# Combine weights by DMA instead of a TensorE product, first tokens routed in the last piece, new slots

## The chip, the cores and the metric

One NeuronCore of a Trainium2 chip runs the whole kernel, in one launch. The metric is device time in microseconds, the median of several runs. Engines are named as in the profile: PE (TensorE) with its weight loads PEld, DVE (VectorE), ACT (ScalarE), POOL (GpSimd), SP (the queue that issues all DMAs of this kernel).

## The reference, cut to what matters

```python
h = layernorm(x) * (1 + ca) + sa
x = x + ga * mamba2(h)                     # 64 heads of 64, state 128, chunks of 128 tokens
h = layernorm(x) * (1 + cb) + sb           # (4096, 256)
probs = softmax(h @ gate_weight.T)         # 32 experts
...                                        # top 8, cut at a cumulated share of 0.8, renormalised
combine = sum(one_hot(top_idx, 32) * rw[..., None], axis=1)
for e in range(32):                        # inner size 96 each, 3072 together
    g, u = split(h @ w_gu[e].T, 2)
    out += ((silu(g) * u) @ w_d[e].T) * combine[:, e:e+1]
x = x + gb * out
```

x has 4 x 1024 tokens of 256 channels, in float32.

## The kernel before, in words

The kernel has two stages, one after the other. All five engines have programs written out by hand, with semaphores between them, so the order of the work is the order in each program.

**First stage (mixer).** It runs over 8 pieces of 512 tokens (`sc`), in each over 8 groups of 512 inner channels (`k` counts the 64 groups), in each over 4 chunks of 128 tokens (`n` counts the 256 chunks; `u`, 0 to 31, is the chunk's place in its piece). Beside its chunks, each engine does small steps for the next piece (layer norm, B, C, dt, their cumulated sums) in *slots*: a table in `slot`, `slot_end` or `taken` says at which `u` which step is done. All products of a slot go through one PSUM bank, `bs` (bank 3), which the chunks use as well. The last piece has no next piece, so its slots are mostly empty. Lines that matter: L454 to L456 (x and z projections in three products), L575 (chunk output), L612 (output projection), L621 (sums of squares), L1293 (convolution on DVE), L1154 (B and C convolution, a slot step), L1692 (squares summed on POOL).

**Between the stages.** SP asks for the expert weights (`wgu_raw`, four loads at L410; `wd_raw`, L411). After the last piece's norm and residual, DVE sets `first_done` (L1378). ACT waits for it and rounds the weights to their high parts (L1061, L1062), POOL subtracts for the low parts (L1778 gate and up, L1779 down), eight of 24 tiles ahead (`AHEAD = 8`). SP loads the first tokens (L417), and DVE, POOL, PE and ACT route them (L1396 to L1495, with products at L758, L763 and L768).

**Second stage (experts).** It runs over 16 groups of 256 tokens (`g`), in each over 24 tiles of 128 inner channels (`m`). For one tile PE does six products for the gate and six for the up part (L774, L775, L776, each two of three), the combine product of L813, and six for the down part of tile m - 2:

```python
pe.wait_ge(ff_hid, g * FT + m)
pe.matmul(bank[4][:, 0:TOK], esel[:, m, :], comb_t[:, r, :], start=True, stop=True).then_inc(cb_mm, 1)
```

`esel` holds zeros and ones; the product spreads each expert's combine weight over the 128 channels of the tile, in PSUM bank 4. The weights are held as three bfloat16 parts (`route_parts` on DVE). DVE multiplies the hidden tile with the up part (L1514) and then with bank 4 (L1517), ACT rounds the result (L1069), POOL takes the low part (L1787), and PE's down product follows. Meanwhile the next group is routed, at fixed `m` (`ROUTE_PE`, `ROUTE_EXP`). SP stores a group's output and loads the tokens after the next one (L425, L427). The 16 groups run as eight pairs; the six pairs in the middle are a hardware loop (`Fori`).

Of the kernel before, what the change touches and what calls it, by code (L numbers as in the profile page):

```python
# [6 lines left out]
ALU = mybir.AluOpType  # L7
ACT = mybir.ActivationFunctionType
AX = mybir.AxisListType
# [40 lines left out]
DVE_STEPS = ["st0", "st1", "st2", "st3", "ag0", "ag1", "ag2", "ag3", "ve", "raw", "abs", "edge", "zz", "b0", "b1", "b2",  # L50
             "den", "rec", "c0", "c1", "c2", "gram", "dt", "da", "floor", "r", "lg1", "pa2"]
# [6 lines left out]
def adaln_mamba_moe(nc, x, w_in, conv_w, conv_b, a_row, d_col, dt_bias, norm_w, w_out, gate_t, wgu, wd, c_t, wmod,  # L58
                    ident, ident_bf, tril, neg_mask, head_sel, pair_sel, expert_sel, keep, out):
    ctx = ExitStack()  # L60
    with ctx:
# [14 lines left out]

        ident_sb = sb("ident_sb", [P, P])
# [14 lines left out]

        wx_raw = sb("wx_raw", [P, KD, GT * P])
# [7 lines left out]
        h32 = sb("h32", [P, KD, SUP])  # L101
        x_ln = sb("x_ln", [P, CH, DM])
        wbc = sb("wbc", [P, KD, 2 * NSTATE + HEADS])
        raw_bc = sb("raw_bc", [P, 2, HALO + SUP])
        b_t = sb("b_t", [P, SUP])
# [7 lines left out]
        d_a = sb("d_a", [P, CH * HEADS])  # L113
        cs = sb("cs", [P, CH * HEADS])
        cs_hi = sb("cs_hi", [P, CH * HEADS], BF16)
        cs_r = sb("cs_r", [P, CH * HEADS])
        cs_mid = sb("cs_mid", [P, CH * HEADS], BF16)
# [4 lines left out]
        stats = sb("stats", [P, CH, 6])  # L122
        mv = sb("mv", [P, CH, 2])
        veps = sb("veps", [P, CH])
        rstd = sb("rstd", [P, CH])

        x_t = sb("x_t", [P, 2, GT, SUP])
        z_t = sb("z_t", [P, 2, GT, SUP])
        c_tt = sb("c_tt", [P, 2, SUP])
        state = sb("state", [P, DI])  # L130
        wout = sb("wout", [P, 2, GT, DM])
        dtx = sb("dtx", [P, 2, GT * P])
# [9 lines left out]
        x_res = sb("x_res", [P, CH, DM])  # L142
# [20 lines left out]
        head8 = sb("head8", [GP, GH], BF16)  # L163
        gtmp = dtx_dec[:, :, :].rearrange("p r n -> p (r n)").rearrange("p (b d) -> p b d", b=BATCH)
# [15 lines left out]
        esel = sb("esel", [PARTS * EXPERTS, FT, P], BF16)  # L180
        x2 = sb("x2", [P, 2, TT, DM])
        x2_hat = sb("x2_hat", [P, TT, DM])
        x2_out = sb("x2_out", [P, TT, DM])
        h2 = sb("h2", [P, KD, TOK])
        h2_hi = sb("h2_hi", [P, 2, KD, TOK], F32R)
        h2_lo = sb("h2_lo", [P, 2, KD, TOK], F32R)
# [3 lines left out]
        comb_t = sb("comb_t", [PARTS * EXPERTS, 2, TOK], BF16)  # L190
        small_parts = [TT * 6, TT * 2, TT, TT, TT * EXPERTS, TT, TT * EXPERTS, TT, TT, TT * 40, TT * TOPK, TT,
                       TT * TOPK, TT * TOPK, TT * TOPK, TT * TOPK, TT * TOPK, TT * 40,
                       TT * EXPERTS, TT * EXPERTS, TT, TT, TT * EXPERTS, TT * PARTS * EXPERTS]
        small = sb("small", [P, sum(small_parts)])
        small_at = [sum(small_parts[:i]) for i in range(len(small_parts))]
        (st2, mv2, ve2, rs2, lg, mx1, ex, sm1, rc1, pb, top, s8, cu0, cu1, act8, am1, tr8, rep, ms, kept, sm2,
         rc2, comb, pt) = [small[:, at:at + w] for at, w in zip(small_at, small_parts)]
        cbh = sb("cbh", [P, TT * EXPERTS], BF16)[:, :]
        cbm = sb("cbm", [P, TT * EXPERTS], BF16)[:, :]
        cbr = sb("cbr", [P, TT * EXPERTS])[:, :]  # L200

        def names(text):
            return [sem(n) for n in text.split()]
# [49 lines left out]
        def _(sp):  # L253
# [115 lines left out]
            for k in range(NIT):  # L369
                sc, g = divmod(k, NGRP)  # L370
                for c in range(CH):
# [17 lines left out]
                    if u == 12 and sc + 2 < NSUP:  # L389
                        load_xln(sc + 2)  # L390
# [1531 lines left out]
```

## Time and profile before

| | us |
|---|---|
| Median of 3 runs (lowest, highest) | 3387.14 (3385.35, 3388.99) |
| The profiled execution's own time | 3390.66 |
| Its span in the trace | 3388.8 |
| Mean granted TensorE clock | 0.977 of full speed |
| Busy share of the span: PE, DVE, ACT, POOL | 93%, 69%, 54%, 56% |

An engine's busy time counts its computing instructions alone. Matmuls are pipelined and overlap in the records, so the distance from one start to the next is the price of a matmul, not its duration. In a timeline, "[t <-X]" says that the engine sat idle for t before the instruction and that X released it.

### The profile page before, as it was taken

What the parts mean: (1) busy time and instruction counts of PE and PEld (TensorE: products, weight loads), DVE (VectorE), ACT (ScalarE), POOL (GpSimd) and SP (SyncE); (2) the same over time, 40 slices, a digit from 0 to 9 for tenths busy, and PEclk for the clock granted to TensorE, in tenths of its full rate; (3) what the DMA queues carried; (4) which work ended last, traced back from release to release, by engine and by line L of the source; (5) the groups of instructions that cost most, each with busy time, mean ns of one, the idle gap of its engine ahead of it and who ended that gap; (6) DMA issues with size and microseconds to landing.
All of it is one profiled execution on the core that took longest, in us unless ns stands there. A gap on an engine that the chain in (4) does not pass through costs nothing.

```text
span 3388.8 us, 61209 instructions
## 1 busy us (share of the span) xinstructions
PE 3137.3 (93%) x20928; PEld 2608.6 (77%) x21120; DVE 2347.9 (69%) x5097; ACT 1830.4 (54%) x3156; POOL 1886.3 (56%) x1820
## 2 busy tenths in 40 slices
PE   5889998999999899999999999999499999999999
PEld 3666776777777677677777767777499999999999
DVE  4667777777877877778777787777465555555554
ACT  3656665666666666666666666665343333333332
POOL 2667665676666567676566767666643333233333
PEclk7999999999999999999999999999799999999999
DMA  2223222322222232222223222322300000000000
GB/s 81 77 76 88 83 72 69 93 74 80 71 89 81 66 90 76 69 87 83 73 74 93 71 67 81 90 77 75 127 8 14 8 8 14 8 14 8 10 12 7
DMA packets 204374, 206.99 MB, mean 61 GB/s; under 512 B 21760, under 2 KB 160704, under 8 KB 203296
## 3 DMA queue, kind: packets, MB, share of 16 engines
q1 hardware_dynamic: 204064, 202.95, 20.1%
q8 instruction: 184, 3.01, 0.4%
q14 instruction: 126, 1.03, 0.1%
HBM read 187.69 MB, written 15.20 MB: 60 GB/s over the span
## 4 chain that ended last, share of the span: by engine, by line
PE 66%; DVE 18%; issue 7%; POOL 5%; ACT 3%; SPq 0%; DMA 0%; DVEq 0%; another core or an unknown queue 0%; ACTq 0%; POOLq 0%
PE bank L612 7%; PE bank L454 7%; PE bank L774 6%; PE bank L775 6%; PE bank L776 6%; PE bank L456 6%; PE bank L455 6%; PE bank L575 5%; DVE x_t L1293 5%; PE bank L595 4%; PE bank L556 3%; PE bank L526 2%; PE bank L540 2%; PE bank L813 1%; DVE state L1265 1%
## 5 line engine op out<-in xcount | busy, mean ns | idle before, releaser
L1293 DVE SCALAR_TENSOR_TENSOR x_t<-bank,cw,x_t 128x509 f32<-128x509 f32 (+2 forms) x768 | 572.0, 745 | 134.6 <-ACT x_t L932 115.6
L1787 POOL TENSOR_TENSOR hid_lo<-hid,hid_hi 128x256 fp32r<-128x256 f32 x384 | 284.4, 741 | 637.4 <-ACT hid_hi L1069 637.4
L1676 POOL TENSOR_TENSOR z_t<-z_t,x_t 128x512 f32<-128x512 f32 x256 | 332.8, 1300 | 537.8 <-DVE x_t L1276 537.4
L612 PE MATMUL bank<-wout,z_t 128*128 128x256 f32 x2048 | 490.6, 383 | 9.1 <-POOL z_t L1676 9.1
L1079 ACT ACTIVATE hid<-bank 128x256 f32<-128x256 f32 x384 | 147.5, 384 | 595.2 <-PE bank L776 595.0
L612 PEld LDWEIGHTS bank<-wout,z_t 128*128 128x128 f32 x2048 | 387.6, 192 | 99.9 <-issue 32.2
L774 PE MATMUL bank<-h_hi,wgu_hi 128*128 128x256 f32 x1536 | 442.5, 288 | 8.8 <-issue 8.8
L775 PE MATMUL bank<-h_lo,wgu_hi 128*128 128x256 f32 x1536 | 436.8, 284 | 0.2 <-issue 0.2
L776 PE MATMUL bank<-h_hi,wgu_lo 128*128 128x256 f32 x1536 | 435.3, 283 | 0.0
L948 ACT ACTIVATE bank<-bank 128x512 f32<-128x512 f32 x512 | 280.1, 579 | 253.9 <-remote 216.8
L1514 DVE TENSOR_TENSOR hid<-hid,bank 128x256 f32<-128x256 f32 x384 | 161.6, 421 | 354.7 <-PE bank L776 303.8
L1237 DVE TENSOR_TENSOR mix<-bank,gram 128x512 f32<-128x512 f32 x512 | 350.7, 685 | 66.2 <-ACT bank L948 43.5
L1227 DVE TENSOR_TENSOR dtx<-bank,dt 128x512 f32<-128x512 f32 x256 | 175.8, 687 | 291.3 <-PE bank L526 270.3
L575 PEld LDWEIGHTS bank<-mix,dtx 128*64 128x64 f32 x4096 | 219.5, 136 | 148.6 <-issue 148.6
L1692 POOL TENSOR_TENSOR sq_acc<-sq_acc,sq_tile 128x512 f32<-128x512 f32 x248 | 318.7, 1285 | 0.7
L575 PE MATMUL bank<-mix,dtx 128*64 128x128 f32 x4096 | 280.1, 279 | 31.7 <-DVE bank L1248 31.3
L1276 DVE SCALAR_TENSOR_TENSOR x_t<-x_t,dcol,bank 128x128 f32<-128x128 f32 x1024 | 286.0, 341 | 33.3 <-PE bank L575 32.7
L774 PEld LDWEIGHTS bank<-h_hi,wgu_hi 128*128 128x128 f32 x1536 | 296.5, 193 | 9.8 <-issue 9.8
L1650 POOL TENSOR_TENSOR state<-state,decays 128x512 f32<-128x512 f32 x192 | 203.6, 1060 | 178.1 <-PE bank L556 178.1
L776 PEld LDWEIGHTS bank<-h_hi,wgu_lo 128*128 128x128 f32 x1536 | 296.8, 193 | 0.5 <-issue 0.3
L775 PEld LDWEIGHTS bank<-h_lo,wgu_hi 128*128 128x128 f32 x1536 | 296.9, 193 | 0.0
L932 ACT ACTIVATE x_t<-bank,cb,cw 128x512 f32<-128x512 f32 x256 | 198.5, 776 | 137.3 <-PE bank L456 137.1
(212 smaller groups left out, 7683.0 us busy)
## 6 DMA issues: line engine op xcount, KB each, us to landing
grow<-exp_cs SPq DMA_DIRECT2D x448, 128.0 KB, 3.5
wx_raw<-in_w_in SPq DMA_DIRECT2D x64, 512.0 KB, 4.3
wz_raw<-in_w_in SPq DMA_DIRECT2D x64, 512.0 KB, 4.1
wout<-w_out_norm SPq DMA_DIRECT2D x56, 512.0 KB, 3.3
wgu_raw<-in_wgu SPq DMA_DIRECT2D x4, 1536.0 KB, 14.5
x_ln<-in_x SPq DMA_DIRECT2D x8, 512.0 KB, 5.0
wout<-in_w_out SPq DMA_DIRECT2D x8, 512.0 KB, 3.9
rows_m<-cs_parts SPq DMA_DIRECT2D x256, 6.0 KB
```

The costliest lines, as they stand in the source:

```text
L575: mm = pe.matmul(bi[HD * a:HD * (a + 1), i * P:(i + 1) * P], dtx[:, n % 2, h * HD:(h + 1) * HD], mix[:, n % 2, h // 4, (h % 4) * P:(h % 4 ...
L612: mm = pe.matmul(bacc[c // 2][:, (c % 2) * DM:(c % 2 + 1) * DM], z_t[:, k % 2, i, c * P:(c + 1) * P], wout[:, k % 2, i, :], start=(g == 0 ...
L774: pe.matmul(out, w_h, x_h, start=start, stop=False, **kw)
L775: pe.matmul(out, w_h, x_l, start=False, stop=False, **kw)
L776: return pe.matmul(out, w_l, x_h, start=False, stop=stop, **kw)
L948: act.activation(bu[q][:, :], bu[q][:, :], ACT.Exp).then_inc(a_ex, 1)
L1237: v.tensor_tensor(four(mix[:, n % 2, q, :]), four(bu[q][:, :]), gram[:, sc % 2, c * P:(c + 1) * P].unsqueeze(1).to_broadcast([P, 4, P]), A ...
L1276: ins = v.scalar_tensor_tensor(out=at, in0=at, scalar=dcol[:, m:m + 1], in1=bi[:, i * P:(i + 1) * P], op0=ALU.mult, op1=ALU.add)
L1293: v.scalar_tensor_tensor(out=at[:, shift:SUP], in0=bp[:, 0:SUP - shift], scalar=cw[:, GT * g + i, HALO - shift:HALO - shift + 1], in1=at[: ...
L1676: pool.tensor_tensor(z_t[:, k % 2, :, at], z_t[:, k % 2, :, at], x_t[:, k % 2, :, at], ALU.mult).then_inc(p_gate, 1)
L1692: pool.tensor_tensor(acc, acc, sq_tile[:, j % 2, :], ALU.add).then_inc(p_sq, 1)
L1787: pool.tensor_tensor(hid_lo[:, m % HIDS, :], hid[:, m % 3, :], hid_hi[:, m % HIDS, :].bitcast(F32), ALU.subtract).then_inc(ff_lo, 1)
```

## The change

- **Combine weights.** The product of L813, `esel` and the bfloat16 parts are gone. The routed weights of a group (32 experts x 256 tokens, float32) are stored to DRAM (`comb_d`), and for each tile SP issues two DMAs (`comb_rows`) that read one expert's row each and write it to 32, 64 or 96 partitions of one of six buffers (`comb_b`, `RING = 6`). DVE's second multiplication reads that buffer. A tile's rows wait until the tile six before it is done with its buffer; a group's first rows wait until its weights are stored.
- **First tokens.** The first 256 tokens are loaded and routed in slots of the last piece, through `bs`. `first_done` is gone: ACT starts on the weights when the last projection and the last square are done, `AHEAD` is 3, and the low part of the down weights moves from POOL to DVE. The down weights' load waits for the projections and squares of all but the last channel group. POOL's `root` and `residual` of the last piece come after its first and second weight tile.
- **New slots.** The steps for the next piece are spread over other `u`. On DVE the B and C convolutions with their neighbours stood at 13 (three), 14 (two) and 15 (three), and stand at 11 to 15 in ones and twos. On PE "ht0" moves from 8 to 6, "ht1" from 9 to 8, "dt" from 10 to 9, "b" from 12 to 10, "c" from 13 to 12, "gram" from 17 to 16; ACT, POOL and `taken` follow.
- Buffers are placed anew in SBUF, and SP's loop over pairs is written out.

```diff
+        comb_d = nc.dram_tensor("combine", [2, EXPERTS, TOK], F32, kind="Internal").ap()
+        comb_b = sb("comb_b", [P, RING, TOK])
...
 # SP, first stage, for each chunk
+                    if u == 26 and sc + 1 == NSUP:
+                        sp.wait_ge(rt_ready, 1)
+                        sp.dma_start(comb_d[0], comb_t[:, 0, :]).then_inc(st_cb, 16)
+                        sp.wait_ge(st_cb, 16)
+                    if u == 2 and sc + 1 == NSUP:
+                        sp.wait_ge(*act_pro(NSUP - 1, "bt"))
+                        sp.wait_ge(st_mid, 16)
+                        for r in range(2):
+                            sp.dma_start(x2[:, r], mid_rows[r * TOK:(r + 1) * TOK, :]...
...
 # SP, between the stages and second stage
+            sp.wait_ge(o_mm, CH * (NIT - 1))
+            sp.wait_ge(a_sq, GT * (NIT - 1))
             sp.dma_start(wd_raw[:, :, :], wd[:, :, :]).then_inc(ld_wd, 16)
+            sp.wait_ge(o_mm, CH * NIT)
+            def comb_rows(g, r, m):
+                if not (is_first(g) and m < RING):
+                    sp.wait_ge(ff_hid, g * FT + (m - RING + 1))
+                e = P * m // INTER
+                cut = INTER * (e + 1) - P * m
+                for lo, hi, ex_ in ((0, cut, e), (cut, P, e + 1)):
+                    sp.dma_start(comb_b[lo:hi, m % RING, :], comb_d[r, ex_:ex_ + 1, :].to_broadcast([hi - lo, TOK])
+                                 ).then_inc(ld_cb[m % RING], 16)
+            def tokens(g, r, last=False):
+                for m in range(RING if is_first(g) else 0, FT):
+                    if m == RING + 1 and not is_first(g):
+                        sp.wait_ge(ff_out, g)
+                        sp.dma_start(group(out_rows, g - 1), x2_out[:, :, :]).then_inc(st_out, 16)
+                        if not last:
+                            sp.dma_start(x2[:, 1 - r], group(mid_rows, g + 1))...
+                    comb_rows(g, r, m)
+                if not last:
+                    sp.wait_ge(rt_ready, g + 2)
+                    sp.dma_start(comb_d[1 - r], comb_t[:, 1 - r, :]).then_inc(st_cb, 16)
+                    sp.wait_ge(st_cb, g * 16 + 32)
...
 # PE, second stage
+                    if first and m == 1:
+                        pe.wait_ge(d_ssq, NSUP)
-                    if m == 0:
-                        pe.wait_ge(rt_ready, g + 1)
-                    if m >= 1 or not first:
-                        pe.wait_ge(ff_hid, g * FT + m)
-                    pe.matmul(bank[4][:, 0:TOK], esel[:, m, :], comb_t[:, r, :], start=True,
-                              stop=True).then_inc(cb_mm, 1)
...
 # ACT, first weight tile
-                    act.wait_ge(first_done, 1)
+                    act.wait_ge(o_mm, CH * NIT)
+                    act.wait_ge(a_sq, GT * NIT)
...
 # DVE, slots of the first stage
-                now = {0: ("st0", "st1"), 1: ("st2", "st3"), 2: ("ag0", "ve"), 10: ("raw", "raw"), 11: ("abs", "edge"), 12: ("zz", "zz"),
-                       13: ("b0", "b2"), 14: ("den", "rec"), 15: ("c0", "c2"), 17: ("gram", "floor"), ...
+                now = {0: ("st0", "st1"), 1: ("st2", "ag1"), 2: ("ag2", "ve"), 3: ("edge", "edge"), 9: ("raw", "raw"), 10: ("abs", "abs"),
+                       11: ("b0", "b1"), 12: ("b2", "zz"), 13: ("c0", "c1"), 14: ("c2", "den"), 15: ("rec", "rec"), 16: ("gram", "gram"),
+                       17: ("dt", "floor"), ...
+                if sc + 1 == NSUP:
+                    if u == 4:
+                        v.memset(pb, -1.0)
+                        route_stats(0, 0)
+                        v.wait_ge(prep, TT)
+                        route_var(0)
+                    elif u == 6:
+                        route_hat(0, 0)
...
+                    elif u == 22:
+                        route_take(0, 0, bs)
...
 # DVE, second stage
+            def weights_down_lo(m):
+                v.wait_ge(w_hi, m + 1)
+                v.tensor_tensor(wd_lo[:, m, :], wd_raw[:, m, :], wd_hi[:, m, :].bitcast(F32), ALU.subtract).then_inc(w_dlo, 1)
...
+                    if first and m + AHEAD < FT:
+                        weights_down_lo(m + AHEAD)
-                    v.wait_ge(cb_mm, g * FT + (m + 1))
-                    v.tensor_tensor(hid[:, m % 3, :], hid[:, m % 3, :], bank[4][:, 0:TOK], ALU.mult).then_inc(ff_hid, 1)
+                    v.wait_ge(ld_cb[m % RING], g * (32 * (FT // RING)) + 32 * (m // RING + 1))
+                    v.tensor_tensor(hid[:, m % 3, :], hid[:, m % 3, :], comb_b[:, m % RING, :], ALU.mult).then_inc(ff_hid, 1)
...
-ROUTE_PE = [6, 8, 10, 20]
+ROUTE_PE = [6, 8, 10, 18]
-AHEAD = 8
+RING = 6
+AHEAD = 3
```

## Rows read from the trace of the kernel before

**Rows 1.** Busy time by stage: us, then PE, PEld, DVE, ACT, POOL, clock, DMA share, GB/s
```profile
1600.00:1900.00 300.00, 282.53 (x1741) 220.33 (x1764) 232.85 (x446) 195.49 (x293) 194.13 (x159) 0.99 0.27 79
...
2380.00:2400.00 20.00, 4.07 (x20) 3.21 (x16) 3.08 (x10) 4.82 (x11) 12.50 (x10) 0.70 0.71 300
2400.00:2420.00 20.00, 3.30 (x12) 2.37 (x12) 10.96 (x27) 8.47 (x25) 18.31 (x27) 0.50 0.22 69
...
2600.00:3300.00 700.00, 672.61 (x5528) 652.65 (x5528) 401.57 (x1207) 231.69 (x598) 216.81 (x294) 1.00 0.03 11
```

**Rows 2.** Waits of PE in the second stage: us in total, times, longest
```profile
PE bank L813 <- DVE hid L1517: 24.9, 44, 3.3
```

**Rows 3.** Timeline of one tile near the end, all engines: start, duration
```profile
3367.74 0.28 PE L813 MATMUL bank<-comb_t,esel 96*128 96x256 bf16 x1
...
3367.99 0.74 POOL L1787 TENSOR_TENSOR hid_lo<-hid,hid_hi 128x256 fp32r<-128x256 f32 x1 [1.54 <-ACT hid_hi L1069]
...
3368.46 0.42 DVE L1517 TENSOR_TENSOR hid<-hid,bank 128x256 f32<-128x256 f32 x1
...
3370.02 0.28 PE L813 MATMUL bank<-comb_t,esel 96*128 96x256 bf16 x1
```

**Rows 4.** Timeline of PE, the gate product (L763) of four groups following one another
```profile
2522.87 0.98 PE L763 MATMUL bank<-gate_sb,h 128*128 128x32 f32 x8
2580.56 0.98 PE L763 MATMUL bank<-gate_sb,h 128*128 128x32 f32 x8
2638.98 0.98 PE L763 MATMUL bank<-gate_sb,h 128*128 128x32 f32 x8
2701.20 0.98 PE L763 MATMUL bank<-gate_sb,h 128*128 128x32 f32 x8
```

**Rows 5.** Two DVE lines by themselves: durations in ns, min/median/max
```profile
L1419 DVE TENSOR_TENSOR h_lo<-h,h_hi x32: 425/426/850, 2409.9 to 3294.2; 128x256 fp32r<-128x256 f32 x32
L1517 DVE TENSOR_TENSOR hid<-hid,bank x384: 420/421/424, 2429.7 to 3382.1; 128x256 f32<-128x256 f32 x192
```

**Rows 6.** DMA issues: KB each, median us from issue to landing
```profile
grow<-exp_cs SPq DMA_DIRECT2D x448, 128.0 KB, 3.5
...
out<-x_out SPq DMA_DIRECT2D x16, 256.0 KB, 2.1
wd_raw<-in_wd SPq DMA_DIRECT2D x1, 3072.0 KB, 25.7
```

**Rows 7.** Timeline of SP: start, time the queue was taken, issues merged
```profile
2198.67 1.28 SPq L314 DMA_DIRECT2D grow<-exp_cs  x2
...
2369.65 0.66 SPq L411 DMA_DIRECT2D wd_raw<-in_wd  x1
```

**Rows 8.** Timeline between the stages, PE, ACT and POOL
```profile
2378.46 0.63 ACT L942 ACTIVATE sq_tile<-z_t 128x512 f32<-128x512 f32 x1 [7.79 <-POOL sq_acc L1692]
...
2382.78 1.99 PE L612 MATMUL bank<-wout,z_t 128*128 128x256 f32 x8 [2.57 <-POOL z_t L1676]
...
2388.26 0.63 ACT L942 ACTIVATE sq_tile<-z_t 128x512 f32<-128x512 f32 x1 [0.78 <-POOL sq_acc L1692]
...
2410.43 1.58 POOL L1778 TENSOR_TENSOR wgu_lo<-wgu_raw,wgu_hi 128x256 fp32r<-128x256 f32 x2
...
2425.97 0.66 PE L768 MATMUL bank<-ident_sb,small 128*96 128x128 f32 x2 [10.98 <-DVE small L1488]
2426.28 0.56 PE L774 MATMUL bank<-h_hi,wgu_hi 128*128 128x256 f32 x1
```

**Rows 9.** Waits of PE in the first stage, 372 to 2372 us
```profile
PE bank L454 <- DVE x_t L1293: 32.7, 45, 1.9
PE bank L575 <- DVE bank L1248: 29.8, 36, 2.1
```

**Rows 10.** Busy time of two channel groups of one piece, columns as in rows 1
```profile
1097.40:1141.50 44.10, 37.28 (x208) 28.37 (x211) 35.40 (x61) 25.02 (x36) 23.98 (x19) 0.92 0.22 64
...
1278.70:1311.80 33.10, 32.36 (x198) 24.93 (x201) 27.13 (x55) 21.56 (x34) 23.07 (x23) 1.00 0.25 75
```

More of the change, by code:

```diff
@@ L412, in _ @@
+            for m in range(RING):
+                comb_rows(0, 0, m)
             store_mid(NSUP - 1)
[L414 removed]
             sp.wait_ge(st_mid, 16 * NSUP)
             group = lambda rows, g: rows[bass.ds(g * TOK, TOK), :].rearrange("(j p) d -> p j d", p=P)
[L417 to L419 removed]
@@ L421, in turn @@
-            def turn(i, last=False):
-                for r in range(2):
-                    sp.wait_ge(ff_out, i * 2 + (r + 1))
-                    sp.dma_start(group(out_rows, i * 2 + r), x2_out[:, :, :]).then_inc(st_out, 16)
-                    if not last:
-                        sp.dma_start(x2[:, r], group(mid_rows, i * 2 + (r + 2))).then_inc((ld_even, ld_odd)[r], 16)
-            with sp.Fori(0, NG // 2 - 1) as i:
-                turn(i)
-            turn(NG // 2 - 1, last=True)
+            def tokens(g, r, last=False):
[4 more added lines that the diff above has]
+                        if not last:
+                            sp.dma_start(x2[:, 1 - r], group(mid_rows, g + 1)).then_inc((ld_even, ld_odd)[1 - r], 16)
+                    comb_rows(g, r, m)
[3 more added lines that the diff above has]
+                    sp.wait_ge(st_cb, g * 16 + 32)
@@ L432, in _ @@
+            for g in range(NG):
+                tokens(g, g % 2, last=g == NG - 1)
+            sp.wait_ge(ff_out, NG)
+            sp.dma_start(group(out_rows, NG - 1), x2_out[:, :, :]).then_inc(st_out, 16)
             sp.wait_ge(st_out, 16 * NG)
@@ L688, in slot_end @@
                     pro(sc + 1, now[u])
+                if sc + 1 == NSUP and u in routes:
+                    route_mm(routes.index(u), 0, bs)
             def gate_rows():
@@ L820, in experts @@
                         route_mm(ROUTE_PE.index(m), g + 1)
-            for e in range(N_PMISC):
-                route_mm(e, 0)
-            pe.wait_ge(ld_esel, 16)
             def pair(i, last=False):
@@ L948, in grown, with route_exp @@
                 act.activation(bu[q][:, :], bu[q][:, :], ACT.Exp).then_inc(a_ex, 1)
+            def route_exp(base):
+                act.wait_ge(prep, base * N_PREP + PR_SHIFT)
+                act.activation(ex, lg, ACT.Exp).then_inc(pr_act, 1)
             def wx_high(k):
@@ L1214, in _, with pstep, reached, route_stats @@
             last.then_inc(mod_done, 1)
-            pro_at(0, "raw", "pa2")
+            pro_at(0, "edge", "pa2")
+            made = [0]
+            def pstep(base, ins):
+                made[0] += 1
+                ins.then_inc(prep, 1)
+                v.wait_ge(prep, base * N_PREP + made[0])
+            def reached(n):
+                assert made[0] == n, (made[0], n)
+            def route_stats(r, nth):
+                made[0] = TT
+                v.wait_ge((ld_even, ld_odd)[r], nth * 16 + 16)
+                for j in range(TT):
+                    v.bn_stats(tile3(st2, 6)[:, j, :], x2[:, r, j, :]).then_inc(prep, 1)
@@ L1729, in slot @@
                         pro(sc + 1, name)
+                if sc + 1 == NSUP and u == 5:
+                    rsqrt2(0)
             def root(sc):
@@ L1792, in _ @@
             weights_lo(0)
+            root(NSUP - 1)
             weights_lo(1)
-            rsqrt2(0)
+            residual(NSUP - 1)
             for m in range(2, AHEAD):
```

370 lines of the change are left out of this document (170 added, 200 removed).

## The prediction

> **What bounds the kernel now.** I read the busy time by stage first, then the waits of PE, then single tiles and groups. In both stages PE is the fullest engine: 94% busy in a stretch of the first, 96% in the second, at a granted clock of 0.99 and 1.00; DVE has 78% and 57% [rows 1]. Between the stages there is a hole: PE does 4.07 and 3.30 us of work in two stretches of 20 us, and the clock falls to 0.50 [rows 1]. So a PE instruction taken out of the second stage is worth its full price, the hole is worth what can be started earlier, and the first stage can gain only where PE waits.
>
> In the second stage one tile takes from 3367.74 to 3370.02, 2.28 us [rows 3]. It holds 19 products, so one costs 0.12 us. PE waits 24.9 us for DVE in front of L813, 44 times [rows 2]. A group without a turn of the hardware loop takes 57.7 and 58.4 us, one with a turn 62.2 us [rows 4]. 24 tiles are 54.7 us of that; the rest is routing products and waits.
>
> **Combine product out, groups 1 to 15.** 18 products by 0.12 us are 2.16 us a tile. Over 24 tiles that saves 2.88 us a group, over 15 groups 43 us. With L813 goes its wait for the tile before: 24.9 / 16 is 1.6 us a group [rows 2]. What is late next is the down product of tile m - 2, behind a chain of L1514, L1517, L1069 and L1787. Three steps of about 0.42 us and POOL's 0.74 [rows 3] are, with the gaps between them, an estimated 2.3 us from the end of the up products, and PE asks for the result two tiles (4.3 us) later. So DVE may be about 2.0 us late, where now it is 2.28 - 1.2 (two steps and gaps), about 1.1. That would end nearly all of the waits.
>
> Against it stands a dearer second multiplication. L1517 reads one operand from PSUM and always takes 0.42 us; L1419, of the same size but with two operands in SBUF, takes 0.43 at the median and 0.85 at most [rows 5]. The new L1517 has two operands in SBUF, and in [rows 3] POOL's L1787 (3367.99 to 3368.73) overlaps just the place where it runs (3368.46). So it takes between 0.42 and 0.85 us; DVE still fits (57% busy plus at most 24 x 0.43 = 10 us in 54), but the slack shrinks to some 1.6 us, and the routing blocks of DVE, which caused the waits, are longer than that. Ends: waits all gone (+23 us over 15 groups), or doubled (-23). I take a gain of 12, half of the way to the good end, because one kind of step (the bfloat16 parts) leaves DVE. Sum for groups 1 to 15: 55 us, ends 20 and 66.
>
> The Trainium skill, "SBUF — State Buffer", section "SBUF: two separate sides", speaks against the change here: a DVE operation with two SBUF inputs and a GpSimd operation that reads SBUF lock each other out for the whole instruction. The 0.85 in [rows 5] agrees with it; if it held at every tile, the result is the first rival's.
>
> **The rows by DMA.** SP issues two DMAs a tile. A pair of `grow` copies, also broadcasts and also 128 KB each, takes the queue 1.28 us, a load of 3 MB 0.66 [rows 7]. Two new ones, each of half the bytes, are bounded by 0.6 (half the pair) and 1.3 us, both below 2.16 us. Landing is 3.5 us for `grow` and at least 2.1 for any [rows 6], against six tiles of 2.16, 13 us, that the ring covers. At a group's turn the store follows DVE's tile 19 and the first rows are wanted at tile 24: five tiles are 10.8 us, against a store of 2.1 to 3.5, an issue of 0.7 and a landing of 2.1 to 3.5, together 4.9 to 7.7. Cost 0; without that cover a late turn would cost up to its excess, 15 times. A group's output store and the load of later tokens now stand behind rows in SP's queue, but those rows only wait for DVE's first tile, which is ahead of `ff_out`. Cost 0.
>
> **Between the stages and group 0.** Now the last projection starts at 2382.78, the last square at 2388.26, the routing's last product is at 2425.97 after PE waited 10.98 us for DVE, and group 0 starts at 2426.28 [rows 8]. Group 0 ends some 25.6 us (11 tiles and two small transposes) before the mark of group 1 at 2522.87 [rows 4], at 2497, so it takes 71 us.
>
> After the change ACT needs the last square (2388.9) and the weights. The down weights are asked for at 2369.65 [rows 7] and land 25.7 us later [rows 6], at 2395.4. The new waits hold that request until the square at 2378.46 [rows 8], the last of the channel group before, is done: some ten us later. The four gate and up loads ahead of it, 6 of the 9 MB, still fill the engines then (300 GB/s in [rows 1], a mean with an idle end), so I leave the landing at 2395.4; the ends are 2389 and, with the whole 25.7 us after 2379, 2405. With 0.9 us on ACT and 1.6 on POOL (L1778, two in [rows 8]) PE starts at about 2398. In group 0 POOL then does 1.6 + 0.74 = 2.3 us a tile. DVE does its two multiplications, the low part of the down weights (0.43 to 0.85) and about 11 us of routing a group (10.96 in [rows 1]), 1.7 to 2.6 us a tile. PE does 2.16, more while its clock is low. 24 tiles by 2.2 to 2.6 are 53 to 63 us; as POOL is busy almost throughout I take the upper end and one us for the cold start, 64. Group 0 ends at 2462, a gain of 35 us; ends 18 (2405 and 72 us) and 51 (2391 and 55). `root` and `residual` of the last piece slip behind weight tiles, hidden, as the tokens that they make are wanted in groups 14 and 15.
>
> **Routing in the last piece.** It adds some 4 us of PE work (3.30 in [rows 1], 0.66 in [rows 8]), recorded at half clock, so 2 to 3 us at full clock, and 11 to 14 us of DVE over five channel groups. Each such group has 6 us free on DVE (27.13 of 33.10 in [rows 10]). POOL gets one small power, ACT one Exp, with its table already in use. I take a loss of 6 us, ends 2 and 15. At u = 26 SP waits for the weights and for a store (2.1 to 3.5 us); behind it stand the `grow` and row copies of chunk 28, asked for a chunk (8.3 us) ahead and landing in 3.5. Cost 0, once at most 4 us.
>
> **New slots.** The group with the B and C steps takes 44.10 us, one without slots 33.10; DVE is busy 35.40 us in it and the clock is 0.92 [rows 10]. PE waits 32.7 and 29.8 us for DVE in 2000 us [rows 9], 9 us for a piece of 286 us. Seven pieces hold slots, so at most 63 us can come back, and the clock's fall with it. DVE's total work stays. Spreading takes about 2 of some 7 us of steps out of the crowded group. A third of 63, about 20 us, is what I take; ends 63 and, as steps come into groups that were free and earlier steps may wait for PE, -10.
>
> **Sum.** 55 + 35 + 20 - 6 = 104 us. The profiled execution took 3390.66 us (span 3388.8), 3.5 above the median; 3390.66 - 104 - 3.5 = 3283 us.
>
> **The rivals.**
> 1. DVE and POOL lock each other out: every new L1517 and routing step pays the 0.85 of [rows 5]. Then groups 1 to 15 gain 20, the stretch between the stages 19 (both near their lower ends): 20 + 19 + 20 - 6 = 53, time 3334. For it: the overlap in [rows 3]. Against: PE waits in 44 places only [rows 2] and DVE has 43% free. Chance 0.12.
> 2. The slots do not help: -5 in place of 20, time 3308. For it: DVE's work is the same. Chance 0.15.
> 3. The slots give back nearly all, 63 in place of 20: 3240. For it: nearly all waits of PE for DVE in [rows 9] are by lines that stand behind slot steps. Chance 0.11.
> 4. Slower: row copies follow one another on the DMA queue instead of overlapping. The ring runs dry, and DVE's second multiplication waits in every tile. Two copies by 2.1 us [rows 6] are 4.2 us a tile; 15 x 24 x (4.2 - 2.16) is 734 us, time about 4017. It decides from 2.16 + 104 / 360 = 2.45 us a pair. Against it: `grow` pairs are issued within 1.28 us [rows 7] and land in 3.5, less than two landings. Chance 0.04.
>
> By "DMA: Bandwidth & Descriptors" of the Trainium skill, section "Anatomy of one DMA", a DMA has a fixed cost of some 2 us, most of it completion; as an estimate, serial copies would then cost what rival 4 says.
>
> **How the numbers follow.** The forecast has 0.55; 0.03 is left for mixtures. The range 3236 to 3332 leaves out rival 4 (0.04), half of rivals 1 and 3 (0.06 and 0.05) and the remainder (0.03). A measurement of this kernel tells 0.2%, 7 us, from no change. Faster by over that: all but rival 4 and mixtures around it, 0.94; within it 0.02; slower 0.04.
>
> **What would show it.** Right: a tile of 2.16 us, groups of about 54.5 us without a turn; no wait at the row copies; PE's first gate product some 14 us after the last projection and group 0 of 64 us; the group of 44.10 us at about 41. Wrong: DVE waiting for a DMA in the second multiplication (rival 4); the new L1517 at a median of 0.8 us with PE waiting for POOL's hid_lo (rival 1); PE's waits in the first stage unchanged (rival 2) or near zero (rival 3); the weights landing after 2400.

## The result, and the profile after

The changed kernel takes 3370.58 us (median of 5 runs, 3365.39 to 3375.0) against 3387.14: a ratio of 0.9946, 95% interval 0.9934 to 0.9958. That is 17 us faster, where 104 were forecast, and outside the range of 3236 to 3332. The profiled execution has a span of 3368.8 us, 20.0 less than before. The first stage lost what the second won; the times of a mark common to both traces share it out.

| | forecast | measured |
|---|---|---|
| Groups 1 to 15 | 55 | 43 |
| Between the stages and group 0 | 35 | 29 |
| New slots (first seven pieces) | 20 | -33 |
| Routing in the last piece | -6 | -19 |
| Sum | 104 | 20 |

The mark is PE's product of the sums of squares (line 621 before, 675 now), once a piece. Its first falls 8 us later than before (457.2 against 449.2), the six pieces after it take 25 us more, the last one (223.3 to 242.7) 19.4. The 8 us are not surely the slots': e3, e4 and e5 below have the same slots and reach the first mark at 450.5 to 451.3. By the medians of e1 and e5 the slots cost 34 and 32 us.

**Second stage.** Starts of PE's gate product for the next group, answering to [rows 4]:

```profile
2545.88 0.97 PE L493 MATMUL bank<-gate_sb,h 128*128 128x32 f32 x8
2600.83 0.97 PE L493 MATMUL bank<-gate_sb,h 128*128 128x32 f32 x8
2656.26 0.97 PE L493 MATMUL bank<-gate_sb,h 128*128 128x32 f32 x8
2715.38 0.97 PE L493 MATMUL bank<-gate_sb,h 128*128 128x32 f32 x8
```

A group without a turn of the loop takes 55.0 and 55.4 us in place of 57.7 and 58.4, one with a turn 59.1 in place of 62.2. The tile, one multiplication of DVE by itself and the copies, answering to [rows 3, 5, 6]:

```profile
3346.92 0.28 PE L809 MATMUL bank<-h_hi,wgu_hi 128*128 128x256 f32 x1
...
3346.93 0.54 DVE L1562 TENSOR_TENSOR hid<-hid,comb_b 128x256 f32<-128x256 f32 x1
...
3349.06 0.28 PE L809 MATMUL bank<-h_hi,wgu_hi 128*128 128x256 f32 x1
```
```profile
L1562 DVE TENSOR_TENSOR hid<-hid,comb_b x384: 424/521/910, 2460.1 to 3361.9; 128x256 f32<-128x256 f32 x192
```
```profile
comb_b<-combine SPq DMA_DIRECT2D x256, 96.0 KB, 2.6
comb_b<-combine SPq DMA_DIRECT2D x256, 64.0 KB, 2.6
comb_b<-combine SPq DMA_DIRECT2D x256, 32.0 KB, 2.3
wd_raw<-in_wd SPq DMA_DIRECT2D x1, 3072.0 KB, 18.3
```

A tile takes 2.14 us. The row copies land in 2.3 to 2.6 us, far inside the ring's six tiles. The second multiplication, now with both operands in SBUF, takes 0.52 us at the median where it took 0.42. What PE still waits for, answering to [rows 2], and what SP waits for (us in total, times, longest):

```profile
PE bank L809 <- POOL hid_lo L1819: 17.9, 47, 1.1
PE bank L809 <- POOL wgu_lo L1809: 9.8, 2, 6.5
PE bank L809 <- issue: 9.4, 5, 1.9
```
```profile
SPq L435 <- DVE hid L1562: 426.6, 290, 4.5
```

The row copies wait for DVE to give buffers back, never DVE for a copy: rival 4 is out.

**Between the stages**, PE with what it waited for, and SP's request for the down weights, answering to [rows 7, 8]:

```profile
2434.24 3.68 PE L666 MATMUL bank<-wout,xz_t 128*128 128x256 f32 x8 [2.57 <-POOL xz_t L1711]
2443.27 1.86 PE L675 MATMUL bank<-ones,sq_acc 128*128 128x1 f32 x8 [5.35 <-POOL sq_acc L1727]
2451.65 0.55 PE L809 MATMUL bank<-h_hi,wgu_hi 128*128 128x256 f32 x1 [6.51 <-POOL wgu_lo L1809]
2459.47 0.58 PE L809 MATMUL bank<-h_hi,wgu_hi 128*128 128x256 f32 x1 [3.33 <-POOL wgu_lo L1809]
```
```profile
2430.62 0.33 SPq L426 DMA_DIRECT2D wd_raw<-in_wd  x1
```

The first expert product starts 17.4 us after the last projection starts, where it was 43.5 us [rows 8]. The weights are asked for at 2430.62 and land 18.3 us later, at 2448.9: they come after the last square, and PE waits for them. From there to the mark of group 1 it is 94.2 us (96.6 before).

**First stage.** Waits of PE from 372 to 2372 us, answering to [rows 9]:

```profile
PE bank L629 <- DVE bank L1384: 41.7, 41, 2.7
PE bank L505 <- DVE xz_t L1429: 36.0, 56, 1.3
...
PE bank L684 <- POOL x_ln L1617: 17.8, 6, 3.0
```

Both waits for DVE grew (29.8 and 32.7 before), and a new one stands beside them: the first transpose (L684, "ht0") waits six times for x_ln, the normalised tokens of the next piece, which POOL makes. Table of the channel groups, from one chunk output of PE to that of the fourth chunk on (mean of pieces 2 to 7; group 1 holds u = 0 to 3, and so on), and the last piece from its first to its last chunk output, each from the profiled execution; the labels are those of the experiments below:

```
                      g1    g2    g3    g4    g5   g6 to g8   six pieces   last piece
before               33.8  35.0  35.5  42.9  38.6    100.8      1719.5       258.2
after                33.3  38.0  39.9  40.7  38.0    100.7      1743.5       276.7
e1  old slots        33.8  34.9  35.5  42.7  38.8    100.8      1719.0       275.5
e2  x_ln early       33.3  34.3  40.1  40.8  38.0    100.7      1722.7       276.9
e3  routing between  33.3  37.8  40.8  41.5  38.0    100.7      1752.3       258.1
e4  weight first     33.3  37.2  40.8  42.0  38.0    100.7      1752.3       276.8
e5  slots alone      33.3  38.2  39.9  40.8  38.0    100.7      1745.3       258.3
e6  half-way slots   33.3  34.3  35.7  39.9  39.5    100.7      1700.2       274.4
e7  routing spread   33.8  34.9  35.5  42.9  39.0    100.8      1721.4       272.3
e8  POOL's order     33.8  34.9  35.5  42.4  38.4    100.8      1714.7       275.5
e9  before y         33.8  34.9  35.5  42.4  38.1    100.8      1713.0       267.9
e10 B, C before y    33.9  34.3  35.7  38.3  39.4    100.7      1693.0       274.6
e11 all              33.8  34.3  35.7  38.3  39.4    100.7      1692.8       265.5
```

The crowded fourth group did get shorter, by 2.2 us, as the spreading meant. But the second lost 3.0 and the third 4.4. Three things can be read off; e2 and e6 test the first two.

First, POOL's timeline up to the transpose at u = 6 of one piece:

```profile
757.96 2.37 POOL L1653 TENSOR_TENSOR wz_lo<-wz_raw,wz_hi 128x1024 fp32r<-128x1024 f32 x1
760.29 1.03 POOL L1607 TENSOR_TENSOR rms<-ssq,minus_half 128x4 f32<-128x4 f32 x1
761.32 2.43 POOL L1617 TENSOR_SCALAR x_ln<-x_ln,mv,rstd 128x256 f32<-128x256 f32 x2
763.72 1.28 POOL L1711 TENSOR_TENSOR xz_t<-xz_t 128x512 f32<-128x512 f32 x1
763.90 0.63 PE L684 MATMUL bank<-ident_sb,x_ln 128*128 128x128 f32 x4 [2.97 <-POOL x_ln L1617]
```

The last two x_ln steps stand at u = 5 behind a weight step of 2.37 us and the root of 1.03; PE, in order, stops for 2.97 us at u = 6. Second, the steps of dt and B ("raw" and "abs" on DVE, "dt" and "b" on PE) come a unit or two earlier into the third group. Busy time of that group in piece 3, after (first fence) and before (second), columns as in [rows 1]:

```profile
779.01:817.52 38.51, 35.96 (x223) 27.87 (x225) 27.63 (x51) 24.71 (x41) 25.37 (x25) 1.00 0.22 63
```
```profile
761.80:796.96 35.16, 34.67 (x223) 27.50 (x225) 26.45 (x51) 24.14 (x39) 25.22 (x25) 1.00 0.24 70
```

PE's idle time there goes from 0.49 to 2.55 us, where DVE is busy 1.2 us longer. Which of the moved steps PE waits for was not separated.

Third, moved steps got longer or shorter by where they stand. DVE lines from 457 to 2200 us after (the last two numbers ahead of the bar's end are busy us and mean ns of one):

```profile
L1186 DVE SCALAR_TENSOR_TENSOR c_tt<-raw_bc,cw,c_tt 128x512 f32<-128x512 f32 x18 | 22.7, 1258 | 0.2
L1186 DVE SCALAR_TENSOR_TENSOR b_t<-raw_bc,cw,b_t 128x512 f32<-128x512 f32 x18 | 13.4, 747 | 0.2
L1197 DVE TENSOR_TENSOR d_a<-dt,arow 128x256 f32<-128x256 f32 x6 | 8.3, 1379 | 0.2
L1166 DVE SCALAR_TENSOR_TENSOR dt_abs<-dt_raw 128x256 f32<-128x256 f32 x6 | 6.7, 1124 | 0.0
L1199 DVE TENSOR_SCALAR d_a<-d_a 128x256 f32<-128x256 f32 x6 | 6.4, 1060 | 0.2
```

The first two rows are the same code on data of the same size, yet the C step takes 1258 ns and the B step 747; before (line 1154), it was the other way round, 750 and 1056. The reason is plainest in the last piece, where the routing's steps are tiny. DVE and POOL between 2277 and 2323 us, after:

```profile
2277.20 1.27 POOL L1711 TENSOR_TENSOR xz_t<-xz_t 128x512 f32<-128x512 f32 x1 [3.47 <-DVE xz_t L1412]
2277.29 0.17 DVE L1303 RECIPROCAL small<-small 128x2 f32<-128x2 f32 x1
2277.49 1.07 DVE L1304 TENSOR_TENSOR small<-small 128x64 f32<-128x64 f32 x1
...
2318.95 1.04 POOL L1685 TENSOR_TENSOR state<-state,decays 128x512 f32<-128x512 f32 x1 [0.29 <-PE bank L610]
2319.01 1.01 DVE L1342 TENSOR_SCALAR small<-small 128x2 f32<-128x2 f32 x1
2319.95 2.35 POOL L1653 TENSOR_TENSOR wz_lo<-wz_raw,wz_hi 128x1024 fp32r<-128x1024 f32 x1
2320.05 0.17 DVE L1343 RECIPROCAL small<-small 128x2 f32<-128x2 f32 x1
2320.25 2.13 DVE L1344 TENSOR_TENSOR small<-small 128x64 f32<-128x64 f32 x1
```

A step on two numbers per partition takes 1.01 us, one on 64 takes 2.13. Each ends within 0.1 us of the end of POOL's instruction (1.07 from 2277.49 is 2278.56, POOL's end 2278.47; 2320.02 and 2319.99; 2322.38 and 2322.30). The reciprocals beside them run in 0.17 us while POOL is busy. So DVE waits inside the instruction, and the profile counts it as busy: no wait is listed anywhere. The longer steps show the same at a distance of their own: all 14 C steps over 0.8 us end 0.54 to 0.55 us after the end of an instruction of POOL, and the 36 of 384 second multiplications (L1562) over 0.6 us all end 0.28 us after one. That these longer steps caused part of the 33 us is not shown: in e6, B and C take 40.9 us together (22.8 and 18.1), more than the 36.1 here (13.4 and 22.7), and e6 is faster.

### The profile page after: what moved, and what is told of

Read it like the earlier page. It is cut to its first block, busy times and chain, and to the rows that moved or that the text cites. A ratio compares the mean times of both kernels' runs of the same rounds, so it can differ in the third digit from the quotient of the medians.

```text
span 3368.8 us, 61001 instructions
## 1 busy us (share of the span) xinstructions
PE 3106.7 (92%) x20544; PEld 2582.9 (77%) x20736; DVE 2391.6 (71%) x5025; ACT 1828.5 (54%) x3156; POOL 1888.1 (56%) x1796
## 4 chain that ended last, share of the span: by engine, by line
PE 48%; issue 19%; DVE 18%; POOL 11%; ACT 4%; DMA 1%; POOLq 0%; SPq 0%; DVEq 0%; ACTq 0%
PE bank L505 7%; PE bank L666 7%; POOL hid_lo L1819 6%; PE bank L507 6%; PE bank L506 6%; DVE xz_t L1429 6%; PE bank L629 5%; PE bank L649 4%; PE bank L610 3%; PE bank L580 2%; PE bank L594 2%; DVE state L1401 2%; DVE xz_t L1412 1%; PE bank L809 1%; PE bank L811 1%
## 5 line engine op out<-in xcount | busy, mean ns | idle before, releaser
L1429 DVE SCALAR_TENSOR_TENSOR xz_t<-bank,cw,xz_t 128x509 f32<-128x509 f32 (+2 forms) x768 | 571.9, 745 | 159.2 <-ACT xz_t L962 140.6
L1711 POOL TENSOR_TENSOR xz_t<-xz_t 128x512 f32<-128x512 f32 x256 | 332.9, 1300 | 572.0 <-DVE xz_t L1412 572.0
L666 PE MATMUL bank<-wout,xz_t 128*128 128x256 f32 x2048 | 492.7, 384 | 2.8 <-POOL xz_t L1711 2.8
L666 PEld LDWEIGHTS bank<-wout,xz_t 128*128 128x128 f32 x2048 | 390.3, 193 | 94.1 <-issue 34.7
L1412 DVE SCALAR_TENSOR_TENSOR xz_t<-xz_t,dcol,bank 128x128 f32<-128x128 f32 x1024 | 286.0, 341 | 32.0 <-PE bank L629 31.7
L962 ACT ACTIVATE xz_t<-bank,cb,cw 128x512 f32<-128x512 f32 x256 | 198.5, 775 | 152.1 <-PE bank L507 152.1
```

The costliest lines, as they stand in the source:

```text
L666: mm = pe.matmul(bacc[c // 2][:, (c % 2) * DM:(c % 2 + 1) * DM], z_t[:, k % 2, i, c * P:(c + 1) * P], wout[:, k % 2, i, :], start=(g == 0 ...
L1412: ins = v.scalar_tensor_tensor(out=at, in0=at, scalar=dcol[:, m:m + 1], in1=bi[:, i * P:(i + 1) * P], op0=ALU.mult, op1=ALU.add)
L1429: v.scalar_tensor_tensor(out=at[:, shift:SUP], in0=bp[:, 0:SUP - shift], scalar=cw[:, GT * g + i, HALO - shift:HALO - shift + 1], in1=at[: ...
L1711: pool.tensor_tensor(z_t[:, k % 2, :, at], z_t[:, k % 2, :, at], x_t[:, k % 2, :, at], ALU.mult).then_inc(p_gate, 1)
```

## The experiments

Each was run beside the kernel before, whose median was 3391.02, 3391.14 and 3391.17 us in the three sets. Kernels with equal slots differ in their six pieces without a cause that was found: with the old slots by 8 us (1713.0 to 1721.4 in the table), in groups 4 and 5, with the new ones by 9 (1743.5 to 1752.3), in groups 2 to 4. So a median of 5 to 10 us less is not by itself an effect, and the pieces concerned decide. In the code below "..." stands for lines that are not shown and ";" joins lines; for e3, e4, e7 and e8 it is a summary.

**e1, the old slots in the changed kernel.** The slot tables of all engines as before; rows, routing in the last piece and all else as changed.

```diff
-now = {6: "ht0", 8: "ht1", 9: "dt", 10: "b", 12: "c", 16: "gram",
+now = {8: "ht0", 9: "ht1", 10: "dt", 12: "b", 13: "c", 17: "gram",
...
-11: ("b0", "b1"), 12: ("b2", "zz"), 13: ("c0", "c1"), 14: ("c2", "den"), 15: ("rec", "rec"),
+12: ("zz", "zz"), 13: ("b0", "b2"), 14: ("den", "rec"), 15: ("c0", "c2"),
```

> The changed kernel with the slot tables of before for the steps of the next piece; the routing in the last piece and the DMA rows stay. Theory A (the new slots lost 33 us in the first seven pieces: ht0 at 6 waits for POOL's normalised rows, dt, raw and b at 9 to 11 wait for one another): pieces again take 285 to 291 us and the run about 3338 us. Theory B (the loss comes from something else that the change brought into the first stage, such as the new places of buffers): pieces stay at 287 to 296 us and the run at 3370.

Measured: 3336.25 us, ratio 0.9828 (0.981 to 0.9846), 34 us less than the changed kernel. The six pieces are back at 1719.0, as theory A has it. The new slots are a loss.

**e5, the new slots alone in the kernel before.** The same edit the other way round, on the kernel before.

> The kernel before with the new slots alone: combine product, rows and routing stay as before. Theory A (the slots by themselves cost some 33 us, as putting the old ones back into the changed kernel gave 34): 3391 + 33 = 3424 us (3415 to 3434), with the first matmul of a piece's first channel group waiting for x_ln at u = 6. The prediction's step (spreading gives 20 us back): 3371. Rival B (the slots only cost in company of the routing in the last piece or of the new places in memory): within 8 us of 3391.

Measured: 3422.96 us, ratio 1.01 (1.0081 to 1.0119): 32 us slower. The slots lose by themselves, in no company; rival B and the prediction's own step fall.

**e2, x_ln early.** The changed kernel with all four x_ln steps at u = 4.

```diff
-now = {4: ["xh0", "xh1"], 5: ["xh2", "xh3"], 8: ["hl0"], 9: ["hl1"],
+now = {4: ["xh0", "xh1", "xh2", "xh3"], 8: ["hl0"], 9: ["hl1"],
```

> The changed kernel with all four steps xh0 to xh3 of POOL at u = 4; before they stood at 4 and 5, behind the low parts of the z weights and the root. Theory A1 (ht0 at u = 6 waits about 3 us only because xh2 and xh3 come late in POOL's queue): the wait of PE for x_ln (17.8 us in six pieces) falls to below 4 us, the second channel group gains 2 to 3.5 us in seven pieces, the run takes about 3352 us. Rival (POOL is full at that place, so the delay only moves to the gating products): the group gains under 1 us and the run stays within 5 us of 3370.

Measured: 3345.05 us, ratio 0.9863 (0.9846 to 0.9879). PE's wait for x_ln is gone. The second group falls from 38.0 to 34.3, below the 35.0 of before; the third stays at 40.1. In the six pieces this is 20.8 us of the 24.0 lost. Against the kernel before, the third group still loses 4.6 us, and the fourth gains 2.1.

**e6, half-way slots.** As e2, with dt, B and C back at the units where they begin before, and DVE's B and C steps still spread.

```diff
+now = {6: "ht0", 8: "ht1", 10: "dt", 12: "b", 13: "c", 17: "gram",
...
+10: ("raw", "raw"), 11: ("abs", "abs"), 12: ("zz", "zz"),
+13: ("b0", "b1"), 14: ("b2", "c0"), 15: ("c1", "c2"), 16: ("den", "rec"), 17: ("gram", "floor"),
```

> The changed kernel with half of its slots: the first transpose stays at u = 6 with all four x_ln steps moved to u = 4, the steps of dt, B and C go back to the units at which they begin in the kernel before (10, 12, 13), and DVE's B and C steps stay spread over four units (13 to 16). Theory A2 (the second channel group loses because dt, raw and abs ask for results a unit too early; spreading in the third group is good by 1.5 to 3 us in each of seven pieces): the old slots' 3336 less 7 by 1 us in the first group and 7 by 2 us in the third: about 3315 (3305 to 3327). Rival (the loss in the second group comes from the x_ln steps on POOL themselves, wherever dt stands): 3340 to 3350 as with the x_ln steps alone at 3345.

Measured: 3315.42 us, ratio 0.9777 (0.976 to 0.9793), as expected of theory A2 (which counts groups from 0: its second and third are g3 and g4 of the table). The third group is at 35.7, the fourth at 39.9 (before 42.9): six pieces take 1700.2, 19 us less than before. So spreading does give about the 20 us that the prediction took, once PE doesn't stand at x_ln and dt, B and C begin at their old units.

**e3, the routing back between the stages.** The first tokens are routed after the last piece again; their combine weights still go through DRAM to the row copies.

```diff
-if sc + 1 == NSUP: ... route_hat(0, 0) ... route_take(0, 0, bs)
+route_stats(0, 0); ... route_take(0, 0)   # ahead of weights_down_lo
```

> The changed kernel with the first tokens' routing between the stages, where it was before; slots and DMA rows stay. Theory A (the routing costs 19 us in the last piece and its chain between the stages costs about as much): the last piece falls from 243 to about 224 us, the first gate product comes about 27 us after the sums of squares in place of 8, and the run is within 6 us of 3370. Rival (routing in the last piece is worth its place): the run takes 3380 us or more. Second rival (the weights' loads hide the chain between the stages): 3355 or less.

Measured: 3367.67 us, ratio 0.993 (0.9913 to 0.9947). The last piece is back at 258.1, 18.6 us less, and PE starts on the experts later by the same: first stage's last chunk output at 2414.13 (after 2430.58), first expert product at 2453.44 (after 2451.65), behind a wait of 7.4 us for the last routing step. The move into the last piece bought nothing: with it the piece takes 18.6 us more, and the kernel from its last chunk output to its end 938.2 us in place of 951.3, only 13.1 less. The medians show 2.9 of these 5.5 us, as the first stage scatters (in e3 the six pieces take 8.8 us more, and the first mark comes 6.7 us sooner).

**e7, the routing spread.** e1, with the routing in lumps of two to seven steps over u = 4 to 26, the reads of the shared bank apart from what follows.

```diff
-9: route_h  10: route_shift  13: softmax  14: shares  15: active  17: mark  22: take
+8, 9: hat  10 to 13: h  14, 15: shift  19: softmax  20, 21: shares  23: active  24, 25: mark  26: take
```

> The changed kernel with the old slots, and the first tokens' routing in the last piece cut into lumps of 2 to 7 small DVE steps over u = 4 to 26 in place of 4 to 22, the reads of the shared bank apart from the steps that follow them. Theory R1 (its 19 us come from lumps of 2 to 5 us on DVE that stand in front of the chunk's own steps): the last piece falls from 277 to some 266 us, time 3336 - 11 = 3325 (3318 to 3331). Rival R2 (they come from DVE's total work, or from each small step waiting for POOL in memory): no change beyond 4 us, 3332 to 3340.

Measured: 3332.63 us, ratio 0.9826 (0.9809 to 0.9842), against e1's 3336.25. The last piece falls by 3.2 us, to 272.3: rival R2 in size. Groups 2 to 5 of it get shorter by 3 to 4 us, but groups 6 and 7 (33.9 and 33.7 in e1) take 40.1 and 37.4, where the shares, their sums and the marks now stand. The additions of the sums (128 x 14 and less) take 1241 ns in the mean, in the second stage 182: the lumps moved, and the waiting came with them.

**e9, routing ahead of the y step.** e1, with the steps of u = 13, 14 and 17 ahead of DVE's y step, which releases POOL's gate product (L1711).

```diff
+slot(n + 2, True)   # early: softmax, shares, mark
 y_of(n + 2)
 mixed(n + 3, 1)
...
 slot(n + 2)
```

> The changed kernel with the old slots; the routing steps of the last piece at u = 13, 14 and 17 stand ahead of DVE's y step (which releases POOL's gate product) instead of behind it; nothing else moves. Theory L (a small DVE step on operands in SBUF ends only when POOL's running operation ends, and behind the y step POOL always runs): the six steps that took 1.0 to 2.1 us fall to 0.2 to 0.25, 5 us of DVE in the third to fifth channel group, and the last piece falls from 275.5 to 269 to 272 us: 3331 us in the mean, as little as the scatter of 3325 to 3340 can show; the last piece's duration decides. Rival (the lumps cost because they stand ahead of the chunk's own steps, whatever they take): last piece 274 to 277, and the steps as long as before.

Measured: 3323.42 us, ratio 0.9804 (0.9787 to 0.9821). The same lines of DVE in the last piece, by themselves:

```profile
2271.11 0.20 DVE L1340 TENSOR_SCALAR small<-small 128x64 f32<-128x64 f32 x1
2271.34 0.22 DVE L1341 TENSOR_TENSOR small<-small 128x64 f32<-128x64 f32 x1
2271.60 0.17 DVE L1342 TENSOR_SCALAR small<-small 128x2 f32<-128x2 f32 x1
2271.80 0.17 DVE L1343 RECIPROCAL small<-small 128x2 f32<-128x2 f32 x1
2272.00 0.23 DVE L1344 TENSOR_TENSOR small<-small 128x64 f32<-128x64 f32 x1
```

L1342 fell from 1.01 to 0.17 us and L1344 from 2.13 to 0.23, with the same work on both engines; the six steps that were longer in e1 take 5.4 us less together, and the last piece fell from 275.5 to 267.9, 7.0 us of it in the fourth and fifth group, where these steps stand (40.4 to 36.1 and 37.8 to 35.1). Theory L holds; the rival falls. What the median fell beyond these 7.6 us (12.8 in all) lies outside the last piece, in work that the edit doesn't touch.

**e10, B and C ahead of the y step.** e6, with DVE's steps of u = 13 and 14 ahead of the y step.

> The half-way slots (3315 us) with DVE's B and C steps of u = 13 and 14 ahead of the y step instead of behind it. Theory L: the mean of these steps falls from 1.27 and 1.01 to about 0.8 us, some 2 us of DVE in the crowded channel group of each piece, of which PE sees 0.5 to 1.5: 3315 - 7 = 3308 (3303 to 3313). Rival (POOL is busy ahead of the y step too, or the y step's delay costs what the steps gain): 3313 to 3322.

Measured: 3310.7 us, ratio 0.976 (0.9744 to 0.9777). The lines in e6 and in e10:

```profile
L1186 DVE SCALAR_TENSOR_TENSOR b_t<-raw_bc,cw,b_t 128x512 f32<-128x512 f32 x18 | 22.8, 1268 | 0.2
L1186 DVE SCALAR_TENSOR_TENSOR c_tt<-raw_bc,cw,c_tt 128x512 f32<-128x512 f32 x18 | 18.1, 1008 | 0.4
```
```profile
L1186 DVE SCALAR_TENSOR_TENSOR c_tt<-raw_bc,cw,c_tt 128x512 f32<-128x512 f32 x18 | 18.0, 998 | 0.4
L1186 DVE SCALAR_TENSOR_TENSOR b_t<-raw_bc,cw,b_t 128x512 f32<-128x512 f32 x18 | 13.4, 744 | 0.2
```

The B steps fell to 744 ns; the mean of C hardly moved, and hides two changes. The one C step that moved (at u = 14) fell from 1526 to 752 ns, and the two left at u = 15 rose from 746 and 752 to 1160 and 1083: there the wait only changed its place. The fourth group takes 38.3 in place of 39.9, and the six pieces lose 7.2 us.

**e8, POOL's order between the stages.** e1, with root and residual of the last piece ahead of the weight tiles.

```diff
-weights_lo(0); root(NSUP - 1); weights_lo(1); residual(NSUP - 1)
+root(NSUP - 1); residual(NSUP - 1); weights_lo(0); weights_lo(1)
```

> The changed kernel with the old slots, and POOL's order between the stages turned: root and residual of the last piece first, then the three weight tiles. Theory P1 (PE waits for the third weight tile 3.3 us because residual stands ahead of it, and for the first one 6.5 us mostly for the landing of the weights): the second wait falls away, the first grows by less than 1 us as root runs before the weights land: 3336 - 3 = 3333 (3330 to 3336). Rival P2 (residual waits for DVE and the store, so weights stand behind it): slower, 3339 to 3346.

Measured: 3325.29 us, ratio 0.9815 (0.9798 to 0.9831). PE's waits for weight tiles in e1 (first two rows) and in e8:

```profile
2422.58 0.55 PE L809 MATMUL bank<-h_hi,wgu_hi 128*128 128x256 f32 x1 [7.04 <-POOL wgu_lo L1808]
2430.40 0.50 PE L809 MATMUL bank<-h_hi,wgu_hi 128*128 128x256 f32 x1 [2.71 <-POOL wgu_lo L1808]
```
```profile
2411.76 0.55 PE L809 MATMUL bank<-h_hi,wgu_hi 128*128 128x256 f32 x1 [7.86 <-POOL wgu_lo L1808]
```

The second wait for a weight tile (2.7 us in e1) is gone, the first grows from 7.0 to 7.9 us: some 2 us gained, less than P1's 3. The other 9 us under e1 lie in the first stage, which this edit doesn't touch: scatter. The verdict rests on the two waits alone.

**e4, the combine weight first.** DVE multiplies by the row before the up part, so that the step after the up product is the one that reads PSUM.

```diff
-hid = hid * up; hid = hid * comb_b
+hid = hid * comb_b; hid = hid * up
```

> The changed kernel with DVE's two multiplications in the other order: combine weights first, ahead of the up products, then the up part from PSUM. Theory C (groups fell by 2.9 us instead of 3.7 because the second multiplication, now 0.52 us with both operands in SBUF, makes the chain to the down product longer, and PE waits 1.1 us a group for the low part): that wait of 17.9 us vanishes, groups without a turn take 53.9 to 54.5 in place of 55.4, the run about 3352 to 3358. Rival (the waits come from DVE's routing steps whatever the order): groups and run stay within 4 us.

Measured: 3370.7 us, ratio 0.9937 (0.9921 to 0.9954): no change, so theory C falls. PE's wait for POOL's low part does drop, from 17.9 to 11.4 us, and groups without a turn get shorter by 0.1 to 0.7 us, but those with a turn take between 0.9 us less and 2.0 more. What else a group holds beyond its 24 tiles stays open.

**e11, all that helped.** e6, the B and C steps and the routing's pure DVE steps ahead of the y step, the routing spread, POOL's order.

> All that helped in one: half-way slots, B and C steps ahead of the y step, the routing of the last piece spread over u = 4 to 26 with its pure DVE steps ahead of the y step, POOL's root and residual ahead of the weight tiles. The sum of the parts: 3315 - 7 - (last piece 274.5 to 266) 8 - 3 = 3297 us (3290 to 3306). Rival (the parts overlap: the last piece stays at 272 as in the spread alone, B and C give nothing): 3308 to 3314.

Measured: 3296.65 us, ratio 0.9721 (0.9705 to 0.9737), at the sum of the parts: 74 us under the changed kernel and 94 under the one before. PE's waits for DVE in the first stage, answering to [rows 9]:

```profile
PE bank L505 <- DVE xz_t L1445: 31.2, 48, 2.0
PE bank L629 <- DVE bank L1400: 19.2, 31, 1.3
```

## Why the prediction was wrong

- **New slots: the step that failed, by its sign.** "Spreading takes about 2 of some 7 us of steps out of the crowded group. A third of 63, about 20 us": it was -33, beyond its lower end of -10. The step looked at the group that gets emptier, and was right there (42.9 to 40.7). It did not look at who makes the results that the earlier steps ask for: its bad end had steps that wait for PE, but here PE waits. x_ln on POOL stands at u = 4 and 5 and PE asks at u = 6. e2 shows this wait to be most of the loss, e6 that without it and without the early dt, B and C steps the spreading gives the 20 us. Of the rivals, number 2 (slots do not help) had the right side and not the size.
- **Routing in the last piece: mis-sized.** "Each such group has 6 us free on DVE ... I take a loss of 6 us, ends 2 and 15": it was 19. Free time by the busy count was no cover: 7.6 us went away when six small steps of DVE no longer waited out POOL's instructions (e9). Of the remaining 10, some 2.9 us may be more waiting of this kind, in steps that e9 left in their places at u = 6 to 10: an estimate from their excess over the shortest duration of the same line (for x_hat 1352 against 411 ns, for h_lo 1147 against 424). The rest is not settled; with the routing spread and partly moved (e11) 7.3 us remain.
- **Combine product out, groups 1 to 15: right for the products, wrong for the waits, 43 in place of 55.** The forecast's 2.16 us a tile became 2.14, and 43 us is what the products alone were to give; the 12 us for shorter waits are the term that missed. "That would end nearly all of the waits" did not come. From the mark of group 1 on, PE's listed waits are 28.2 us (14.4 for POOL's low part, 9.4 without a listed cause, 4.4 for a routing step of DVE), where they were 30.4 (21.0 of them for DVE in front of L813). The second multiplication got dearer (0.52 us at the median, within the forecast's 0.42 to 0.85), but taking it out of the way of the low part shortens that wait by 6.5 us and not the run (e4); so it is not shown to be what ate the 12 us.
- **Rows by DMA: right.** Cost 0; no wait of DVE for a copy is listed. The fixed cost of some 2 us that the prediction cites from the Trainium skill, "DMA: Bandwidth & Descriptors", section "Anatomy of one DMA", is given there for DMAs that GpSimd issues. These copies are issued by SP, and land in 2.3 to 2.6 us.
- **Between the stages and group 0: 29 in place of 35.** PE's first product comes 17.4 us after the last projection, where the forecast had some 14 (its own times, 2398 and 2382.78, make 15.2). The weights land 14.7 us after it, where 12.6 were taken (2395.4 against 2382.78). Group 0 was to save 7 us and saved 2.4. Of the 4.6 us missing, 3.3 are PE's wait for the third weight tile, which stands behind the residual on POOL. "Hidden", the forecast said of that step; e8 shows that it was not.
- **Rival 1, the two engines locking each other out,** was put into the second stage, where it costs little (median 0.52). It sat in the first stage, where POOL's instructions take 1.0 to 2.4 us in place of 0.74. The rows for it were in the trace before: the same B and C code took 1056 and 750 ns, and DVE's 128 small edge additions (L1298, 128 x 3 elements) between 0.15 and 2.03 us, 50 us in all; about 30 of these are waiting, as an estimate from the shortest.

## What to carry to other kernels

Before a step is moved earlier, look up on the timeline when the engine ahead of it delivers what it reads; an emptier slot is no gain if an engine that works in order then stands at it. Compare the mean durations of one instruction at several places: where equal work takes 0.2 us here and 2.1 there, its engine's busy time holds waiting, and room counted from it is not room. Then place such steps ahead of the instruction that releases the other engine, not behind it, and look again at the steps left there, as the wait may only move to them (e10).

## What the runs showed of the hardware

DVE instructions with two operands in SBUF, and some that scale one (TENSOR_SCALAR on float32), waited for the end of POOL's running instruction: 0.17 us alone and 1.01 beside POOL for 128 x 2 elements, 0.23 and 2.13 for 128 x 64. The small ones ended within 0.1 us of POOL's end, the lengthened ones of 256 and 512 elements a constant 0.28 and 0.55 us after it. Of 422 instructions with two operands in SBUF that started while one of POOL ran (14 lines of the changed kernel), 419 did not end before it. Reciprocals, and the convolution (L1429, one operand in PSUM, 744 or 745 ns in the mean in every kernel), showed nothing of it. The Trainium skill, "SBUF — State Buffer", section "Who interferes with whom", says that DVE shares one pair of ports with GpSimd, that an instruction with two inputs in SBUF (beside one of GpSimd that reads SBUF), or a tensor_scalar in a mode with two ports, needs it, and that the one that comes second is blocked for the whole of the other's instruction. The trace agrees (1.01 and 2.13 us, each up to POOL's end); in which mode a TENSOR_SCALAR ran, no run here shows. e9 shows that the order alone changes the wait. What the forecast had not counted on was the size in the first stage: up to 1.9 us of waiting in one instruction, at many steps, and none of it in a list of waits.
